# MLP input of a small language model: transposition by DMA instead of TensorE, with the fp16 split ahead of it

### What is the reference?

```python
h = tok(x, ...)                                   # 16 samples of 256 tokens, 256 features
h = h + attn(layernorm(h), ...)                   # linear attention, then an MLP:
    # x = layernorm(residual + attention)          (x2 in the kernel)
    # m = gelu(x @ w1.T + b1)                      (up projection, 256 -> 1024)
    # x = layernorm(x + m @ w2.T + b2)             (down projection, 1024 -> 256)
h = h + ffn(layernorm(h), ...)                    # gated layer with int8-like quantization
```

### Which lines change?

The sample's x2 is split into fp16 halves in its natural layout, ScalarE copying from x_all and VectorE subtracting, both from SBUF. Then the sync engine issues eight transposing DMAs a sample (two halves, two feature blocks, two token blocks), each of 128 x 128 fp16, straight to x2T. The transposes on TensorE, their two PSUM banks and the DMA that copied the sample are gone. ScalarE's copy moves ahead of the gelus of its step, VectorE's subtraction from the end of its step to its middle, ahead of the first low half of the hidden layer.

```diff
--- before.py
+++ after.py
@@ -170,7 +170,6 @@
 
         bank2 = [psum[0], psum[1]]
         bank1 = psum[2:6]
-        x2T_bank = [bank1[2], bank1[0]]
         down_bank = [bank1[3], bank1[1]]
 
 
@@ -262,7 +261,7 @@
         wd_b = carve("work", [DC, I], BF16)
         assert room["work"] <= after_y
         room["work"] = after_y
-        x2r = [carve("work", [NT, D], F32) for _ in range(2)]
+        x2s = [[carve("work", [NT, D], F16) for _ in range(2)] for _ in range(2)]
         x2T = [[carve("work", [DC, S], F16) for _ in range(2)] for _ in range(2)]
         v_f = [carve("work", [NT, H, PD], F32) for _ in range(2)]
         kvT = carve("work", [S], F32)
@@ -373,13 +372,13 @@
                 if part not in (ALL, "turn"):
                     return
                 if live(t, B):
-                    after(sp, "x2T_mm", t - 1)
-                    after(sp, "x2b", t - 1)
-                    if isinstance(t, int):
-                        after(sp, "x2", min(t + 1, B))
-                    if isinstance(t, int) and t == 5:
-                        after(sp, "x2", B)
-                    sp.dma_start(x2r[u], x_all[:, ds(t * (NT * D), NT * D)]).then_inc(sem(f"x2_in{u}"), 16)
+                    after(sp, "up_mm", HC // 2 * t - HC // 2)
+                    for hl, name in enumerate(("x2_hi", "x2_lo")):
+                        after(sp, name, t + 1)
+                        for c in range(DC):
+                            for k in range(NT):
+                                sp.dma_start(x2T[u][hl][:, c, k * P:(k + 1) * P], x2s[u][hl][:, k, c * P:(c + 1) * P],
+                                             transpose=True).then_inc(sem(f"x2T_in{u}"), 16)
                 if isinstance(t, int) and t == 3:
                     sp.wait_ge(sem("x2"), B)
                     for dst, src in ((wg_raw, w_gate), (wu_raw, w_up)):
@@ -507,8 +506,6 @@
                     after(pe, "qf_lo1", s + 1)
                     for k in range(NT):
                         dst = job_bank(t, u, f"attn{k}")
-                        if isinstance(t, int) and t == B + 2:
-                            after(pe, "x2T_lo", 1)
                         for g in range(PAIRS):
                             mm = split_mm(dst[:, g * 2 * HV:(g + 1) * 2 * HV],
                                           [qf[hl][:, slot(g), k * P:(k + 1) * P] for hl in range(2)],
@@ -581,13 +578,12 @@
             def hidden_pe(t, u, part=ALL):
                 w = (u + 1) % 2
                 for when, step, name, count in (
-                        ("turn", 0, "q_hi", B), ("turn", 1, "an", 2 * B - 2), ("up", 1, "qfeat", 2 * B),
-                        ("up", 1, "weights_lo", 4), ("turn", 2, "an", 2 * B), ("turn", 3, "y", B)):
+                        ("up", 1, "qfeat", 2 * B), ("up", 1, "weights_lo", 4), ("down", 3, "y", B)):
                     if isinstance(t, int) and t == step and part in (ALL, when):
                         after(pe, name, count)
                 s = t - 1
                 if live(s, B) and part in (ALL, "up"):
-                    after(pe, "x2T_lo", s + 1)
+                    after(pe, f"x2T_in{w}", landed(s, w, 2 * DC * NT))
                     for q in range(HC // 2):
                         after(pe, "gelu", HC * s - HC + 2 * q + 2)
                         for m in range(2):
@@ -597,15 +593,6 @@
                                 mm = split_mm(dst, [w1_hl[:, hl, c, i * P:(i + 1) * P] for hl in range(2)],
                                               [x2T[w][hl][:, c, :] for hl in range(2)], c == 0, c == DC - 1)
                         mm.then_inc(sem("up_mm"), 1)
-                s = t
-                if live(s, B) and part in (ALL, "turn"):
-                    after(pe, f"x2_in{u}", landed(s, u, 1))
-                    after(pe, "x2T_lo", s - 1)
-                    for c in range(DC):
-                        for k in range(NT):
-                            mm = pe.transpose(x2T_bank[u][:, c * S + k * P:c * S + (k + 1) * P],
-                                              x2r[u][:, k, c * P:(c + 1) * P], ident[:, :])
-                    mm.then_inc(sem("x2T_mm"), 1)
                 s = t - 2
                 if live(s, B) and part in (ALL, "down"):
                     after(pe, "hid_lo", 2 * s + 2)
@@ -630,7 +617,6 @@
                         mm = pe.transpose(dst[:, i * P:(i + 1) * P], src[:, i, c * P:(c + 1) * P], identb[:, :])
                 mm.then_inc(sem("wguT_mm"), 1)
             pe.wait_ge(sem("weights_int"), 4)
-            after(pe, "x2T_lo", B)
             after(pe, "y2", B)
             for i in range(IC + 1):
                 dst = bank1[1 + i // 4][:, 128 * (i % 4):128 * (i % 4) + 128].bitcast(BF16)
@@ -846,6 +832,11 @@
                     after(act, "qf_lo0", B)
                     after(act, "qf_lo0b", B)
                     after(act, "qf_lo1", B)
+                s = t
+                if live(s, B) and part in (ALL, "turn"):
+                    after(act, "x2", s + 1)
+                    after(act, f"x2T_in{u}", landed(s - 2, u, 2 * DC * NT))
+                    A(x2s[u][0].rearrange("p k d -> p (k d)"), x_all[:, slice_of(s)], ACT.Copy).then_inc(sem("x2_hi"), 1)
                 s = t - 1
                 if live(s, B) and part in (ALL, "up"):
                     for c in range(HC):
@@ -859,13 +850,6 @@
                             after(act, "gelu", HC * s + c + 1)
                             after(act, "down_mm", s - 1)
                             A(hid_hl[w][0][:, 4 * k:4 * k + 4, :], hid[k], ACT.Copy).then_inc(sem("hid_hi"), 1)
-                s = t
-                if live(s, B) and part in (ALL, "turn"):
-                    after(act, "x2T_mm", s + 1)
-                    after(act, "up_mm", HC // 2 * s - HC // 2)
-                    A(x2T[u][0], x2T_bank[u][:, :].rearrange("p (c n) -> p c n", c=DC), ACT.Copy
-                      ).then_inc(sem("x2T_hi"), 1)
-
                 if isinstance(t, int) and t in (6, 8, 10):
                     n = (t - 6) // 2
                     raw = (wg_raw, wu_raw, wd_raw)[n]
@@ -1283,6 +1267,12 @@
                     ins.then_inc(sem("ag4"), 1)
                     after(dve, "ag4", s + 1)
                     TS(veps[:, 1, :], mv[:, 1, :, 1], EPS_LN, None, ALU.add).then_inc(sem("veps4"), 1)
+                s = t
+                if live(s, B) and part in (ALL, "turn"):
+                    after(dve, "x2_hi", s + 1)
+                    after(dve, f"x2T_in{u}", landed(s - 2, u, 2 * DC * NT))
+                    TT(x2s[u][1].rearrange("p k d -> p (k d)"), x_all[:, slice_of(s)],
+                       x2s[u][0].rearrange("p k d -> p (k d)"), ALU.subtract).then_inc(sem("x2_lo"), 1)
                 s = t - 1
                 if live(s, B) and part in (ALL, "up"):
                     hidden_low(s, 0)
@@ -1311,12 +1301,6 @@
                 s = t - 1
                 if live(s, B) and part in (ALL, "up"):
                     hidden_low(s, 1)
-                s = t
-                if live(s, B) and part in (ALL, "turn"):
-                    after(dve, "x2T_hi", s + 1)
-                    after(dve, "up_mm", HC // 2 * s - HC // 2)
-                    TT(x2T[u][1], x2T_bank[u][:, :].rearrange("p (c n) -> p c n", c=DC), x2T[u][0], ALU.subtract
-                       ).then_inc(sem("x2T_lo"), 1)
                 s = t - 4
                 if live(s, B):
                     after(dve, "x3", NT * s + NT)
@@ -1513,9 +1497,10 @@
                     pool.tensor_tensor(h1[w], h1[w], rows(beta_r[:, :]), ALU.add).then_inc(sem("h1_beta"), 1)
                 s = t
                 if live(s, B):
-                    after(pool, f"x2_in{u}", landed(s, u, 1))
+                    after(pool, "x2", s + 1)
                     after(pool, "y2", s - 1)
-                    pool.tensor_tensor(x2b[u], x2r[u], rows(b2_r[:, :]), ALU.add).then_inc(sem("x2b"), 1)
+                    pool.tensor_tensor(x2b[u], x_all[:, slice_of(s)].rearrange("p (k d) -> p k d", d=D),
+                                       rows(b2_r[:, :]), ALU.add).then_inc(sem("x2b"), 1)
 
             both_layers(pool, attention_pool, hidden_pool)
```

### Where does the old version spend its time?

How to read it: one execution, slowest core, us unless ns; L and a number is a source line. 1 busy time by engine, 2 the same in 40 slices (tenths; PEclk the granted TensorE clock), 3 DMA queues, 4 the chain that set the end, 5 groups by cost and what they waited for, 6 DMA issues and landing times.

```text
span 602.1 us, 15544 instructions
## 1 busy us (share of the span) xinstructions
PE 480.2 (80%) x5927; PEld 375.6 (62%) x5932; DVE 492.8 (82%) x1083; ACT 379.4 (63%) x573; POOL 281.3 (47%) x247
## 2 busy tenths in 40 slices
PE   0065898888888888886999999999999537777576
PEld 0044677777777777765888888888898413332343
DVE  8747688888888888867758899999999847999798
ACT  1527777777777777766844486475463426776794
POOL 2001356666666666656647566657656502221000
PEclk9978999999999999988999999999999759999799
DMA  5250000100000110000005000000000000000044
GB/s 137 64 174 19 19 21 20 20 17 17 17 17 17 17 52 0 3 2 19 20 1 189 19 36 19 19 36 19 19 19 3 0 0 0 2 0 0 0 140 139
DMA packets 17456, 20.08 MB, mean 33 GB/s; under 512 B 2389, under 2 KB 14466, under 8 KB 17410
## 3 DMA queue, kind: packets, MB, share of 16 engines
q1 hardware_dynamic: 17410, 19.46, 10.5%
HBM read 11.05 MB, written 4.21 MB: 25 GB/s over the span
## 4 chain that ended last, share of the span: by engine, by line
DVE 27%; issue 25%; PE 19%; POOL 12%; ACT 11%; SPq 2%; DMA 2%; DVEq 1%; ACTq 1%; POOLq 0%
PE bank L413 15%; DVE work L1119 6%; POOL rstd L1450 5%; ACT work L828 3%; POOL work L1474 3%; SPq L322 2%; POOL work L1471 2%; DVE x_all L1309 2%; DVE stats L1143 2%; DVE work L1163 2%; DVE work L1136 1%; ACT hid_w L935 1%; POOL hid_w L1529 1%; ACT work L773 1%; DVE stats L1271 1%
## 5 line engine op out<-in xcount | busy, mean ns | idle before, releaser
L1450 POOL TENSOR_TENSOR rstd<-veps,mhalf 128x2 f32<-128x2 f32 x64 | 52.7, 831 | 100.7 <-DVE veps L1207 57.2
L856 ACT ACTIVATE work<-bank,b_c 128x256 f32<-128x256 f32 x128 | 52.5, 469 | 69.7 <-PE bank L413 69.7
L413 PE MATMUL bank<-work,hid_w 128*128 128x256 f16 x768 | 86.5, 273 | 2.9 <-DVE work L1318 2.0
L1119 DVE SCALAR_TENSOR_TENSOR work<-work,bank 128x1024 f32<-128x1024 f32 x64 | 77.7, 1216 | 12.9 <-ACT work L754 11.8
L413 PE MATMUL bank<-hid_w,work 128*128 128x256 f16 x768 | 86.3, 273 | 0.0
L413 PEld LDWEIGHTS bank<-work,hid_w 128*128 128x128 f16 x768 | 74.7, 98 | 12.8 <-DVE work L1318 3.2
L413 PEld LDWEIGHTS bank<-hid_w,work 128*128 128x128 f16 x768 | 75.1, 98 | 8.5
L413 PE MATMUL bank<-work,wqkv_hl 128*128 128x256 f16 x384 | 50.8, 286 | 14.5 <-DVE work L1163 14.5
L413 PEld LDWEIGHTS bank<-work,wqkv_hl 128*128 128x128 f16 x384 | 38.1, 102 | 22.1 <-DVE work L1163 15.7
L754 ACT ACTIVATE work<-bank,cols 128x1024 f32<-128x1024 f32 x32 | 35.6, 1117 | 15.8 <-PE bank L530 15.8
L1245 DVE TENSOR_TENSOR work<-work 128x1024 f16<-128x1024 f32 x32 | 40.4, 1262 | 5.7 <-ACT work L861 5.7
(11 more groups left out here) (214 smaller groups left out, 1121.6 us busy)
## 6 DMA issues: line engine op xcount, KB each, us to landing
work<-x_all SPq DMA_DIRECT2D x16, 256.0 KB, 2.4
out_h<-x_all SPq DMA_DIRECT2D x7, 512.0 KB, 2.9
tokb<-in_x SPq DMA_DIRECT2D x16, 128.0 KB
tokb<-in_x SPq DMA_DIRECT2D x16, 122.0 KB
x_all<-in_w1T SPq DMA_DIRECT2D x1, 1024.0 KB, 4.9
x_all<-in_w2T SPq DMA_DIRECT2D x1, 1024.0 KB, 7.5
h_all<-in_wqkvT SPq DMA_DIRECT2D x1, 768.0 KB, 7.7
work<-in_w_down SPq DMA_DIRECT2D x1, 704.0 KB, 6.3
```

What stands on the lines that cost most here:

```text
L413: mm = pe.matmul(dst, lhs[a], rhs[b], start=first and n == 0, stop=last and n == 2)
L856: A(hid[k][:, g, :], bank2[k][:, g * S:(g + 1) * S], ACT.Gelu, scale=1.0 / WEIGHT_UP, bias=b1_c[:, c:c + 1]).then_inc(sem("gelu"), 1)
L1119: STT(out=f, in0=f, scalar=1.0, in1=bank2[k][:, :], op0=ALU.min, op1=ALU.max).then_inc(sem(name), 1)
L1450: pool.tensor_tensor(rstd[:, (n - 1) % 2, :], veps[:, (n - 1) % 2, :], mhalf[:, :], ALU.pow).then_inc(sem(f"rstd{n}"), 1)
```

### How long did it take before?

| | before |
|---|---|
| median of 3 runs | 605.81 us (600.74 to 606.43) |
| the profiled execution: time, span | 603.89 us, 602.1 us |
| busy share of the span: TensorE, VectorE, ScalarE, GpSimd | 80%, 82%, 63%, 47% |
| mean granted TensorE clock over the span | 0.957 of full speed |
| stretch 330 to 474 us (MLP steps), busy in each 12 us, mean: TensorE, VectorE, ScalarE, GpSimd | 11.67, 11.05, 6.61, 7.44 us |
| granted TensorE clock in that stretch | 1.00 |
| share of DMA in the first 12 us of it | 0.06 |

### What was predicted before the run?

TensorE was taken to bound the sixteen MLP steps. Transposes removed (7.0 us) and late waits removed (2.5 us) made 9.5 us, of which 6 us was counted because of VectorE, giving 600 us, range 590 to 625 us.

### Faster or slower?

The kernel now needs 3.6% more time.

| | before | after |
|---|---|---|
| median | 604.72 us (600.74 to 606.43, 4 runs) | 625.92 us (623.65 to 628.89, 4 runs) |
| ratio after to before | | 1.0359 (95% interval 1.0319 to 1.0398) |
| profiled execution: time, span | 603.89, 602.1 us | 628.89, 627.1 us |
| first up projection starts | 287.96 us | 288.37 us |
| third up projection starts | 308.56 us | 322.61 us |

The kernel is 3.6% slower. From the first up projection to the sixteenth, it went from 167.0 to 190.6 us: 23.6 us of the 25.0 us by which the span of the profiled execution grew (it is the longest of the four; the median grew by 21.2 us). They are not spread evenly. By the third up projection 13.6 us are lost (34.24 - 20.60), by the fifth 17.7 us, and the last eleven steps add only 5.9 us.

What follows compares the result with a forecast made beforehand.

Steps and rivals of the forecast that it cites:

- The gain that was forecast: In the sixteen MLP steps, transposes and late waits off TensorE: 6 us counted of 9.5, as VectorE is busy 92%.
- late waits: Up projections held until VectorE finishes the second half of the transposed input; four such waits, about 2.5 us, would go.
- The chain of VectorE's subtraction, four transfers, up projection: In each MLP step, from subtraction's end at 349.1 to next up projection at 353.4: 4.2 us needed, 4.3 us free.
- its term for the issue: Sync engine's queue ahead of the last of four transfers: 3 x 0.60 us, assuming transposing costs no more than copying.
- the landing: Last transfer before the up projection: 2.4 us from issue to landing, taken from plain transfers.
- the strongest way to the other side: Each transposing transfer takes 1.2 us of the queue, four need 6.0 us; about 624 us. Slower by over 1%: 0.37.
- That each step would lose 1.3 us in that case: At 1.2 us a transposing transfer, every MLP step becomes 12.2 us instead of 10.9, for 14 steps.
- That the first halves are sent earlier and have time: In the MLP steps, only the four transfers behind VectorE's subtraction were counted; the first halves' transfers were given no cost.

### Why was the prediction wrong?

The main cause of the measured outcome, 604.72 to 625.92 us, is the price of issuing a transposing transfer: each of the eight a sample held the sync engine's queue for 1.23 us, and TensorE waited 25.6 us in all for them to land (18.8 us of it by the trace's own account; one wait of 6.8 us is put down to them by its times). With the same eight transfers as plain copies of the same bytes, at 0.60 us each and with the transposition left out, the kernel took 594.69 us and TensorE waited 1.1 us for them. With four transposing transfers of twice the size, at 1.25 us each and everything computed, it took 596.67 us and TensorE waited 1.4 us. The order of instructions and the work of the compute engines are the same in these kernels; only the transfers and their number differ.

Point by point:

- **The gain that was forecast, 6 us from transposes and late waits taken off TensorE: right in kind, and 8.9 us in size.** It is there as soon as the transfers are out of the way. With half as many transfers of twice the size the kernel took 596.67 us, 8.9 us less than the 605.59 us of the kernel before beside it, and a step took 10.49 us instead of 10.93. The late waits, counted at about 2.5 us, were 2.0 us in the three places that the trace lists.
- **The chain of VectorE's subtraction, four transfers, up projection, put at 3 x 0.60 + 2.4 = 4.2 us where 4.3 us were free: this is the step that failed.** Its form was right and its term for the issue was mis-sized, since it took the price of a plain transfer. The chain measured 6.1 us (368.3 to 374.42), 3 x 1.23 + 2.4. That the landing came out as the 2.4 us put in was luck: those were read from a 256 KB copy, a plain copy of the 32 KB size landed in 1.8 us. The prediction had said that no row of the kernel before shows what transposing costs, named 1.2 us as the strongest way to the other side, and priced it at 624 us, but did not take it as likeliest; the measured 625.92 us also lies just above its range, which ended at 625.
- **That each step would lose 1.3 us in that case, fourteen times: wrong in where, and close in the sum only by luck.** The last eleven steps lost 5.9 us together, half a microsecond each. VectorE does its subtraction earlier in some steps than in others, and four of the fifteen up projections behind the first had no wait at all. The rest, 17.7 us, was lost by the fifth up projection.
- **That the first halves are sent earlier and have time: wrong in the steps where attention hands over to the MLP.** There ScalarE splits the sample just ahead of its use, so all eight transfers are in the chain (11.7 us from the start of ScalarE's copy at 288.92 to the up projection at 300.63), and 13.6 us were lost by the third up projection. With the splits of the two samples moved forward, one ahead of the last two attention steps and one between them, the kernel took 615.12 us: 10.8 us of the loss came back. When both were moved ahead of the two steps, so far forward that ScalarE had to stand 11.0 us for a buffer still being read, the total stayed at 624.82 us.
- **What the prediction left out: the clock.** Ahead of four late up projections TensorE stood idle for 2.1 to 6.8 us, and these four ran at a granted clock of 0.65 to 0.76 of full speed, a mixture of the two levels, 1.2 and 2.4 GHz; they took 7.08 to 8.22 us instead of 5.40. That is 8.3 us on top of the waits, read from the lengths of these four. With half as many transfers, and no wait above 1.3 us in the stage, every up projection took 5.40 to 5.42 us.

The Trainium skill, "Advanced Engine Details and Errata", section "X-Bar Transpose (TRN2)", says that "TRN2 transpose DMAs are as fast as regular DMAs". For transfers of 32 KB from SBUF to SBUF the runs here differ: 1.23 against 0.60 us of the queue, and 2.4 against 1.8 us from issue to landing. The measurement decides.

What stays open: how the 24 us split between the issue price and the 0.6 us of later landing was not tried apart. The kernel with half as many transfers, which land in 2.3 us, says that the landing alone does no harm here. Between the third and the fifth up projection 4.1 us were lost (17.7 - 13.6), and there the transfers also stood behind the loads of the next layer's weights in the same queue. No run moved these loads; with four transfers a sample the fifth up projection had no wait.

### What carries over to other kernels?

A transfer on the chain to a busy engine is priced by the issues ahead of the last transfer plus one landing (3 x 1.23 + 2.4 = 6.1 us for four here), and a kind of transfer that the trace doesn't yet show has to be given a price of its own, with a range that covers twice the nearest one (here it was 1.23 against 0.60 us). Cut the number of transfers before moving them: here four of 128 x 256 instead of eight of 128 x 128 turned 3.6% slower into 1.4% faster. Look also at the first steps of a stage, where what is "sent early" in the steady state may be sent just in time.

### What was not expected of the hardware?

A transposing DMA of 128 x 256 fp16 held the queue as long as one of 128 x 128 (1.25 and 1.23 us). And in the kernel after the change TensorE's idle times of 5.65, 6.78, 4.37 and 2.09 us were each followed by an up projection at a lower granted clock for part of its length (8.22, 7.47, 7.08 and 7.08 us instead of 5.40). The length of the idle time alone does not tell: with the splits moved forward, one of 2.15 us was followed by an up projection of 5.42 us.
